# Transfer order in the head, x split by chunks, the place of one exponential, and a third PSUM bank for an output projection

## What was changed

In the head, SP issues after x tiles 0 to 3 first W_in, then x tiles 4 to 7, then (behind the clearing of `raw`) W_out and bias; ScalarE keeps the router's weights and decay. GpSimd stores the zero rows before its fifth `by_quarter` copy and behind the landing of W_out, from a row of `xnT` (batch 3), and VectorE waits for them before `tile_evac(12)`. `xb_hi` and `xb_lo` work in four chunks of 128x512, and `in_proj` waits chunk by chunk in its first quarter, for x and, in batch 0, for W_in. `logits(2)` moves behind `in_proj(0)`. ScalarE makes the exponential of decay ahead of its first square root. `out_proj` takes its bank from three, `p_y[0]`, `p_y[1]` and `p_tx`, by i % 3 over all 16 tiles i, and waits for `base` of tile i - 3.

```diff
--- before.py
+++ after.py
@@ -224,6 +224,7 @@
         p_tx = ps("p_tx")
         p_a, p_b = p_y[2], p_y[3]
         p_th = p_gu[2]
+        p_out = (p_y[0], p_y[1], p_tx)
 
         s_x = [sem(f"x_loaded{i}") for i in range(4)]
         s_x0 = [sem(f"x_first_loaded{i}") for i in range(4)]
@@ -401,8 +402,13 @@
 
             for t in range(4):
                 sp.dma_start(first4[:, t, :], tile_rows(x, t)).then_inc(s_x0[t], 16)
+            sp.dma_start(nat[0], w_in.rearrange("(j p) d -> p j d", p=P)).then_inc(s_nat[0], 16)
             for t in range(4, 8):
                 load_tile(t % 4, tile_rows(x, t))
+            sp.wait_ge(s_rawz, 1)
+            sp.dma_start(nat[1], w_out.rearrange("(j p) d -> p j d", p=P)).then_inc(s_nat[1], 16)
+            sp.dma_start(bias_b[:], bias.rearrange("(a n) -> a n", a=1).to_broadcast([P, D])
+                         ).then_inc(s_biasl, 16)
             for t in range(4):
                 store_xn(t)
             for t in range(8, TILES):
@@ -487,7 +493,7 @@
         @block.gpsimd
         def _(pool):
             g = nc.gpsimd
-            zrow = scan[:, 0, :]
+            zrow = xnT[:, B - 1, 0, :]
             g.memset(ident[:], 0.0).then_inc(s_pool0, 1)
             pool.wait_ge(s_pool0, 1)
             g.affine_select(out=ident[:], in_=ident[:], compare_op=ALU.not_equal, fill=1.0, base=0,
@@ -496,10 +502,6 @@
             g.memset(raw[:, 0, WW - D:WW], 0.0).then_inc(s_rawz, 1)
             g.memset(raw[:, 1, WW - D:WW], 0.0).then_inc(s_rawz, 1)
             pool.wait_ge(s_pool0, 2)
-            for dst in (xn_rows, out):
-                pool.dma_start(dst[T:ROWS, :].rearrange("(a p) d -> p a d", p=P),
-                               zrow.unsqueeze(1).to_broadcast([P, 4, D])).then_inc(s_zero, 16)
-
 
             tb = table[0:TABLE, :].rearrange("(b s) two -> b (s two)", s=P)
             for i, tile in enumerate((sg, h_sb)):
@@ -530,6 +532,11 @@
             g.memset(reset.rearrange("p (e i) -> p e i", i=TILES)[:, :, 0:1], 0.0).then_inc(s_reset, 1)
 
             for t in range(TILES):
+                if t == 4:
+                    pool.wait_ge(s_nat[1], 16)
+                    for dst in (xn_rows, out):
+                        pool.dma_start(dst[T:ROWS, :].rearrange("(a p) d -> p a d", p=P),
+                                       zrow.unsqueeze(1).to_broadcast([P, 4, D])).then_inc(s_zero, 16)
                 pool.wait_ge(s_xn, t + 1)
                 if t >= 4:
                     pool.wait_ge(s_xns[t % 4], 16 * (t // 4))
@@ -650,11 +657,6 @@
             a = nc.scalar
             act.dma_start(wg_nat, wg).then_inc(s_wgl, 16)
             act.dma_start(dec[:, 0, :], decay.rearrange("(p m) -> p m", m=DC)).then_inc(s_decl, 16)
-            act.dma_start(bias_b[:], bias.rearrange("(a n) -> a n", a=1).to_broadcast([P, D])
-                          ).then_inc(s_biasl, 16)
-            act.wait_ge(s_rawz, 1)
-            for i, w in ((0, w_in), (1, w_out)):
-                act.dma_start(nat[i], w.rearrange("(j p) d -> p j d", p=P)).then_inc(s_nat[i], 16)
 
             def copy(dst, src, scale=1.0):
                 return a.activation(dst, src, ACT.Copy, scale=scale)
@@ -737,7 +739,8 @@
                 act.wait_ge(s_xnT, TPB * (b + 1))
                 if b >= 1:
                     act.wait_ge(s_in, DC * b)
-                copy(xb[0], xnT[:, b]).then_inc(s_xbh, 1)
+                for c in range(DC):
+                    copy(xb[0][:, c, :], xnT[:, b, c, :]).then_inc(s_xbh, 1)
 
             def q(b, chunks=range(DC)):
                 for m in chunks:
@@ -753,6 +756,8 @@
                         act.wait_ge(s_out, TPB * b)
                     copy(st[0][:, m, :], scan[:, m, :]).then_inc(s_sth, 1)
 
+            act.wait_ge(s_decl, 16)
+            a.activation(dec[:, 1, :], dec[:, 0, :], ACT.Exp, scale=-1.0).then_inc(s_dece, 1)
             act.wait_ge(s_eps, 1)
             a.activation(unused[:], epst[:], ACT.Sqrt, bias=epst[:])
             normalise(0)
@@ -762,8 +767,6 @@
             xb_hi(0)
             wT_hi(0, 2)
             wT_hi(0, 3)
-            act.wait_ge(s_decl, 16)
-            a.activation(dec[:, 1, :], dec[:, 0, :], ACT.Exp, scale=-1.0).then_inc(s_dece, 1)
             normalise(4)
             normalise(6)
             act.wait_ge(s_dec, 3)
@@ -955,11 +958,14 @@
                 last.then_inc(s_cn, 1)
 
             def in_proj(b, tiles=()):
-                pe.wait_ge(s_xb, b + 1)
                 for m in range(DC):
                     if DC * b + m >= 2:
                         pe.wait_ge(s_q, DC * b + m - 1)
                     for c in range(DC):
+                        if m == 0:
+                            pe.wait_ge(s_xb, DC * b + c + 1)
+                        if m == 0 and b == 0:
+                            pe.wait_ge(s_wT, c + 1)
                         mm = three(p_gu[m % 2][:], [w[:, c, m::DC] for w in w_inT],
                                    [v[:, c, :] for v in xb], c == 0, c == DC - 1)
                     mm.then_inc(s_in, 1)
@@ -971,12 +977,15 @@
                         tile_T(tiles[2 * m - 1])
 
             def out_proj(b):
+                if b == 0:
+                    pe.wait_ge(s_xnT, TILES)
                 pe.wait_ge(s_st, DC * b + DC)
                 for t in range(TPB):
-                    if TPB * b + t >= 2:
-                        pe.wait_ge(s_base, TPB * b + t - 1)
+                    i = TPB * b + t
+                    if i >= 3:
+                        pe.wait_ge(s_base, i - 2)
                     for m in range(DC):
-                        mm = three(p_y[t % 2][:], [v[:, m, t * P:(t + 1) * P] for v in st],
+                        mm = three(p_out[i % 3][:], [v[:, m, t * P:(t + 1) * P] for v in st],
                                    [w[:, m, :] for w in w_outT], m == 0, m == DC - 1)
                     mm.then_inc(s_out, 1)
 
@@ -988,10 +997,8 @@
             w_T(0, 2)
             w_T(0, 3)
             logits(1)
-            logits(2)
-            pe.wait_ge(s_wT, DC)
             in_proj(0, range(4, 8))
-            for t in range(3, 8):
+            for t in range(2, 8):
                 logits(t)
             in_proj(1, range(8, 12))
             for t in (8, 10):
@@ -1105,7 +1112,7 @@
             def y_free(u, t):
                 if u == 0:
                     if t < 2:
-                        pe.wait_ge(s_base, TILES - 1 + t)
+                        pe.wait_ge(s_base, (TILES, TILES - 2)[t])
                     else:
                         pe.wait_ge(s_pos, 1)
                 elif u <= SH:
@@ -1202,6 +1209,8 @@
 
             def tile_evac(t):
                 dve.wait_ge(s_xnt, t + 1)
+                if t == TILES - TPB:
+                    dve.wait_ge(s_zero, 32)
                 v.tensor_copy(xnT[:, t // TPB, :, t % TPB * P:(t % TPB + 1) * P],
                               (p_tx, p_th)[t % 2][:].rearrange("p (c t) -> p c t", c=DC)
                               ).then_inc(s_xnT, 1)
@@ -1422,8 +1431,9 @@
                     ).then_inc(s_wT, 1)
 
             def xb_lo(b):
-                dve.wait_ge(s_xbh, b + 1)
-                low(xb[1], xnT[:, b], xb[0]).then_inc(s_xb, 1)
+                for c in range(DC):
+                    dve.wait_ge(s_xbh, DC * b + c + 1)
+                    low(xb[1][:, c, :], xnT[:, b, c, :], xb[0][:, c, :]).then_inc(s_xb, 1)
 
             def scans(b, parts=()):
                 for m in range(DC):
@@ -1444,7 +1454,7 @@
                 for t in range(TPB * b, TPB * (b + 1)):
                     dve.wait_ge(s_out, t + 1)
                     if t < 4:
-                        v.tensor_tensor(first4[:, t, :], p_y[t % 2][:], first4[:, t, :], ALU.add
+                        v.tensor_tensor(first4[:, t, :], p_out[t % 3][:], first4[:, t, :], ALU.add
                                         ).then_inc(s_base, 1)
                     else:
                         dve.wait_ge(s_x[t % 4], 16 * (TILES // 4 - 1 + t // 4))
@@ -1453,7 +1463,7 @@
                             dve.wait_ge(s_xnt, TILES)
                         if t >= 6:
                             dve.wait_ge(s_bst[t % 2], 16 * (t // 2 - 2))
-                        v.tensor_tensor(y_sb[2 + t % 2], p_y[t % 2][:], xring[:, t % 4, :], ALU.add
+                        v.tensor_tensor(y_sb[2 + t % 2], p_out[t % 3][:], xring[:, t % 4, :], ALU.add
                                         ).then_inc(s_base, 1)
                     for part in parts[t % TPB:t % TPB + 1]:
                         part()
@@ -1496,7 +1506,6 @@
 
                 return after_first, after_second, after_third
 
-            dve.wait_ge(s_zero, 32)
             scans(0, between(0))
             xb_lo(1)
             st_lo(0)
```

## The computation

```
attention:  projected = xn @ W_in.T
            d = sigmoid(decay)
            state = d * state + (1 - d) * projected[t]     # along the 512 steps of each batch
            result = states @ W_out.T + bias
ffn:        scores = softmax(xn @ wg_router.T)             # 32 experts
            6 largest per row, weights made to sum to 1
            routed = sum over the 6 of  w * (silu(r @ w_gate[e]) * (r @ w_up[e])) @ w_down[e]   # F = 352
            shared = (silu(xn @ ws_gate) * (xn @ ws_up)) @ ws_down                              # F = 704
```

## The kernel as it stood

| what | us |
|---|---|
| median of three runs | 1011.45 (1006.72 to 1017.74) |
| the profiled execution | 1009.97 |
| its span, first to last instruction | 1008.2 |
| PE busy | 945.2 (94%) |
| DVE, ACT, POOL busy | 641.1, 498.7, 521.4 |
| mean granted TensorE clock | 0.972 of full |

### One profiled run, no edit

How to read it: one execution, slowest core, us unless ns; L and a number is a source line. 1 busy time by engine, 2 the same in 40 slices (tenths; PEclk the granted TensorE clock), 3 DMA queues, 4 the chain that set the end, 5 groups by cost and what they waited for, 6 DMA issues and landing times.

```text
span 1008.2 us, 14037 instructions
## 1 busy us (share of the span) xinstructions
PE 945.2 (94%) x4595; PEld 846.6 (84%) x4596; DVE 641.1 (64%) x1071; ACT 498.7 (49%) x842; POOL 521.4 (52%) x408
## 2 busy tenths in 40 slices
PE   4999889999999599899999999999999999999992
PEld 4899767777887488799999999999999999998982
DVE  4878687434433275876677667766766766776650
ACT  4642242222221243765667566656756756666551
POOL 5310002777777522566657765665654655645441
PEclk9999989899999799999999999999999999999996
DMA  8505224230205249999898989998899999999842
GB/s 312 167 2 199 96 84 169 87 85 2 85 1 170 76 116 252 233 218 225 236 264 212 230 235 262 213 227 246 241 235 263 242 259 250 244 267 237 210 56 38
DMA packets 125834, 182.59 MB, mean 181 GB/s; under 512 B 19012, under 2 KB 72900, under 8 KB 125760
## 3 DMA queue, kind: packets, MB, share of 16 engines
q1 hardware_dynamic: 97664, 124.24, 39.9%
q0 software_dynamic: 26704, 55.01, 27.2%
q10 hardware_dynamic: 1392, 2.43, 0.7%
HBM read 114.21 MB, written 40.85 MB: 154 GB/s over the span
## 4 chain that ended last, share of the span: by engine, by line
PE 57%; POOL 13%; issue 10%; DVE 6%; DMA 6%; SPq 6%; ACT 1%; POOLq 0%; DVEq 0%; ACTq 0%
PE p_gu L946 10%; PE p_gu L947 10%; PE p_gu L948 10%; POOL slot_table L565 8%; PE p_y L946 6%; PE p_y L947 6%; PE p_y L948 6%; SPq L458 5%; DMA xnT<-xn_rows,ids 2%; PE p_gu L1026 2%; PE p_gu L1024 2%; DMA xnT<-xnT 2%; DMA raw<-L_attn_W_in 1%; POOL scratch L553 1%; POOL out L596 1%
## 5 line engine op out<-in xcount | busy, mean ns | idle before, releaser
L596 POOL DMA_INDIRECT out<-rows,ids x112 | 200.0, 1786 | 228.8 <-ACT rows L660 204.4
L947 PE MATMUL p_gu<-xT_lo,w_hi 128*128 128x512 f32 (+12 forms) x800 | 280.7, 351 | 0.9 <-issue 0.9
L946 PE MATMUL p_gu<-xT_hi,w_hi 128*128 128x512 f32 (+12 forms) x800 | 280.8, 351 | 0.5 <-issue 0.5
L948 PE MATMUL p_gu<-xT_hi,w_lo 128*128 128x512 f32 (+12 forms) x800 | 280.6, 351 | 0.2 <-issue 0.2
L582 POOL DMA_INDIRECT xnT<-xn_rows,ids x112 | 164.8, 1471 | 66.5 <-issue 33.3
L1193 DVE TENSOR_TENSOR w_lo<-raw,w_hi 128x1024 fp32r<-128x1024 f32 (+2 forms) x136 | 164.6, 1212 | 0.0
L946 PE MATMUL p_y<-w_hi,hT_hi 128*128 128x512 f32 (+1 forms) x384 | 154.0, 401 | 9.3 <-ACT rows L660 4.9
L946 PEld LDWEIGHTS p_gu<-xT_hi,w_hi 128*128 128x128 f32 x800 | 150.4, 188 | 13.0 <-issue 2.0
L947 PEld LDWEIGHTS p_gu<-xT_lo,w_hi 128*128 128x128 f32 x800 | 150.5, 188 | 11.4 <-issue 0.5
L948 PEld LDWEIGHTS p_gu<-xT_hi,w_lo 128*128 128x128 f32 x800 | 150.4, 188 | 8.6 <-issue 1.4
L948 PE MATMUL p_y<-w_hi,hT_lo 128*128 128x512 f32 (+1 forms) x384 | 152.3, 397 | 0.6 <-issue 0.6
(11 more groups left out here) (178 smaller groups left out, 1229.5 us busy)
## 6 DMA issues: line engine op xcount, KB each, us to landing
raw<-L_ffn_w_gate SPq DMA_DIRECT2D x32, 704.0 KB
raw<-L_ffn_w_up SPq DMA_DIRECT2D x32, 704.0 KB
xnT<-xnT SPq DMA_DIRECT2D x428, 48.0 KB
raw<-L_ffn_w_down SPq DMA_DIRECT2D x32, 512.0 KB
out<-rows SPq DMA_DIRECT2D x28, 256.0 KB, 2.1
xring<-L_attn_x SPq DMA_DIRECT2D x24, 256.0 KB
raw<-L_ffn_w_down SPq DMA_DIRECT2D x32, 192.0 KB
xnT<-xnT SPq DMA_DIRECT2D x84, 64.0 KB
```

What stands on the lines that cost most here:

```text
L596: pool.indirect_dma_start(out=out[:, :], in_=y_sb[t][0:n, :], in_offset=None, out_offset=bass.IndirectOffsetOnAxis(ap=ids[0:n, col:col + 1 ...
L946: t_.matmul(dst, stat[0], mov[0], start=first, stop=False)
L947: t_.matmul(dst, stat[0], mov[1], start=False, stop=False)
L948: return t_.matmul(dst, stat[1], mov[0], start=False, stop=last)
```

## A guess before measuring

The kernel was taken as one long chain, bound by what it waits for in the first 160 us, on TensorE and VectorE. Head 4.4 plus banks 6.9 gave 11.3 us below 1010.7, so 999.4 us; range 993 to 1007.

## Timing with the edit

Faster: a run takes 1.1% less time than it did.

| | us |
|---|---|
| the kernel before, median of 20 runs | 1011.3 (1006.7 to 1017.7) |
| the changed kernel, median of 20 runs beside them | 1000.25 (997.3 to 1005.7) |
| ratio | 0.9894, 95% interval 0.9874 to 0.9913 |
| profiled execution of the changed kernel | 998.22, span 996.4 (before: 1009.97, span 1008.2) |

The change gains 10.7 us (8.8 to 12.7). The prediction was 11.3 under 1010.7. The total is right.

What follows compares the result with a forecast made beforehand.

Steps and rivals of the forecast that it cites:

- W_in's transposes at 12.0 to 12.9: Head: W_in lands by 8.8, TensorE's readiness decides, transposes start there instead of 17.59; 4.7 to 5.6 us gained.
- Rival (d): Head: W_in lands at 15 or later, 2.5 us of the head gone, 1001.9 us; chance 0.08.
- The exponential delays std by up to 0.9: Head, ScalarE: decay lands at 5.25, std comes at 7.05, 0.9 us late; nothing late if landed by 4.3.
- Chunks 0.8 on VectorE: Head: splitting x in four chunks lets VectorE start its low part at once, gaining 0.8 us.
- q0 moves 5.5 to 6.4: Head: ScalarE's first q, at 32.33 before, comes at 26 or 27; 6.0 us taken.
- rival (a): Head: TensorE falls to 1.2 GHz, leaving 0.3 us of the head, banks 7.2; 1003.5 us; chance 0.15.
- logits(2) costs 1.1, the clock at tiles 6 and 7 0.5: Head, given back: logits(2) behind the projection costs 1.1 us; longer idle may drop the clock, 0 to 1.4, taken 0.5.
- Zero rows, bias and W_out at nothing: Later zero stores, bias and W_out are covered by slack; only W_out at over 21 us would cost anything.
- Banks, first stall: 4.2: Output projection 1: a third bank removes TensorE's 2.71 us wait; counts come at 108.85 instead of 113.05.
- Banks, third projection: 2.7: Output projection 2: VectorE's 2.71 us idle goes, x's low part starts at 140.7; 1.0 lost if low clock lasts.
- (b): Rival: the third bank brings nothing because VectorE is the limit, the head 4.4 us; 1006.3 us; chance 0.08.
- (c): Rival: more routing scatters run beside VectorE, each costing 0.4 us more; slower, 1021 us; chance 0.03.

Runs made afterwards that it cites:

- combined: The changed kernel with tile 12 and 13 stores ahead of ws_down, eleven warm matmuls before the shared experts and logits(2) early: 0.9829 of the kernel before, 994.75 us.
- exp_late: The changed kernel with decay's exponential back between the square roots; profiled span 997.1 us, first q at 25.06.
- after_again: The changed kernel itself, timed and profiled again: 0.9913 of the kernel before, 1003.08 us.
- logits_early: The changed kernel with logits(2) back ahead of the first input projection; no time given, first q to second input projection 17.4 us instead of 18.4.
- transfers_only: The kernel before with only the new order of transfers and the late zero rows: 0.9912 of the kernel before, 8.9 us gained.
- head_only: The changed kernel with the output projection on two banks as before: 0.9958 of the kernel before, 4.2 us gained.
- keep_warm: The changed kernel with eleven unused matmuls in TensorE's idle ahead of the shared experts: 0.991 (0.988 to 0.994) of the kernel before.
- the second timing: The changed kernel timed again in a later group beside the kernel before: 0.9913 (0.9883 to 0.9942).
- x_whole: The changed kernel with x split in one instruction per engine and awaited whole, as before; no time given, first q at 27.96 us.
- w_in_last: The changed kernel with W_in issued behind x tiles 4 to 7, W_out and bias; profiled span 1007.5 us.

## Looking back

### Why the prediction was right, and where it was not

- **"The question is what the chain waits for in the first 160 us."** Right. From slots to the end all kernels but combined took 838 to 841.
- **W_in's transposes at 12.0 to 12.9.** Right: 12.08, and TensorE's readiness decides, with W_in 2.4 us early. It landed at 9.7, not 8.8. Rival (d) did not come.
- **The exponential delays std by up to 0.9.** By 0.4: decay landed in 3.6, not 4.0. exp_late shows that it comes to nothing at q0.
- **Chunks 0.8 on VectorE; q0 moves 5.5 to 6.4.** By 7.3 in the profiled pair, by 6.7 as a mean (31.98 over three traces with the old head, 25.25 over the five with the new one complete). The step mis-sized is the pace. The sum moved W_in's transposes and took everything behind them as long as it was in the earlier trace rows, the first quarter of the projection with 5.0 us "at the slow pace". For q0 the transposes count, for VectorE's work hangs on them: the first eight took 1.98, and now 1.11. The quarter took 3.3, but q0 does not wait for it, as the prediction said; that TensorE was done sooner shows in the idle of the next item. It is rival (a) with its sign turned: the new order did change the clock in the head, upward. The missing idle is not the whole cause, for in after_again, logits_early and transfers_only the first eight took 1.90 to 1.92 with no idle in front, and 1.66 in head_only; what decides it is open.
- **logits(2) costs 1.1, the clock at tiles 6 and 7 0.5.** The logits were right (1.0, logits_early). The idle there grew from 1.08 to 3.52, not to 2.0, since the faster projection was done sooner; the clock fell behind it, as the 0.77 and 0.63 of the next matmuls say, yet q0 to in1 grew by only 0.7 in four of five traces. In the fifth, after_again, it grew by 2.8: that one looks like rival (a). Mean of the net: in1 moved 5.6 (49.6 to 44.0) where 4.4 stood.
- **Zero rows, bias and W_out at nothing.** Right: W_out landed at 15.7, the stores were issued from there to 17.3, and no wait of VectorE for the zeros shows up. Issuing them took 0.82 and 0.77, beside VectorE's low part of x, against 1.00 and 0.82 before.
- **Banks, first stall: 4.2.** 3.2. The 2.71 went to 0.19; two tiles then wait for stores (1.64 and 1.34 on VectorE), as foreseen, before q(3).
- **Banks, third projection: 2.7, with 1.0 lost "if the clock stays down a little longer".** The 2.7 shrank to 2.3, and 1.7 were given back behind it. This is the step that failed. The sum moved VectorE's low part of x 2.7 sooner and asked only whether TensorE would be *late* for it. It had tile 11 run "slowly from 137.28 to 142.6"; behind a stall of 2.16 instead of 4.88 it ran at full pace, in 3.0 instead of 5.3. So TensorE was *early*: tile 11 ended at 129.4, the low part at 132.0. The 2.70 of idle between them cost nothing themselves, but the clock fell in them, and the experts' first matmuls paid for it. keep_warm shows 1.4 of the 1.7, and the count of slow matmuls in the other traces goes with the loss.
- **The banks are wrong if the stretch from in1 to gate shortens by less than 6.** In the profiled pair it went from 95.85 to 88.67, by 7.2, which by this sign is right; the means give 5.3. The test was too short as well: it ended just ahead of the stretch that gave 1.7 back.
- **Rivals.** (b), banks at nothing: no, 3.1 and 4.1, both intervals off zero. The Trainium skill's page "TensorE: Matmul & The Clock Gate", section "HAM oscillation — how this bites in real kernels", had PSUM double-buffering bring no further gain in its kernel; here a third bank did bring some, though 1.7 of the 5.5 that the two stalls gave went to the clock. (c), scatters beside VectorE: no, 1.078 against 1.072.

- **0.62 faster, 0.35 within 1%.** The ratio lies just beyond the bound, with 0.9913 at the end of its interval; the second timing, 0.9913, lies just inside. A forecast of 11 us, so near the bound, could not say more.

The milestones add up to 5.6 + 3.6 = 9.2, the times say 10.7 (8.8 to 12.7) and 8.8 (5.9 to 11.8), and both hold it. By the milestones, the forecast of 11.3 hit because 1.2 too little for the head met 3.3 too much for the banks, and that the two errors had opposite signs is luck. Where the 1.5 us between the milestones and the first time lie stays open: most programs have one trace, and the two of the changed kernel show how far one may lie from another.

### What to carry to other kernels

A stall that is taken away is not gone until one has looked at what its engine now waits for, and whether it comes out of that wait at full clock: price both, too early and too late. Ask for every stretch on TensorE in which of its two paces it will run once the idle in front of it is gone, for here that moved single stretches by 0.7 to 3 us, as much as a wait. Where a part is worth under 1%, one trace of each kernel misleads; take the same stretch from every kernel that shares its code, and let the waits in the rows of before, whoever caused them, name the next edit: the 5 us store stood there all along.

### What the runs showed of the hardware

- The same program, profiled twice, differed by 7.0 us in its span, 4.1 of them by the first output projection. From 43 to 54 TensorE was busy throughout in both, and the granted clock was 0.68 and then 1.00 in the one, 0.50 and then 0.67 in the other.
- Behind the idle of 2.70 us ahead of the shared experts the clock fell in all nine traces that have it, at once or up to three matmuls later, and stayed low for 6 to 14 matmuls of 128x512 (6 in changed, 14 in logits_early). Ten bf16 matmuls in that idle kept it at 1.00 (keep_warm).
- A VectorE instruction on 128x2 took 1.09 instead of 0.16 when GpSimd's copy of 128x512 had started 0.02 us before it. The Trainium skill's page "SBUF — State Buffer", section "SBUF: two separate sides", says that a VectorE operation with two SBUF inputs and a GpSimd operation that reads SBUF lock each other out for the whole instruction; the trace agrees, down to an instruction of two elements a partition. In x_whole that makes the head 1.2 us later; for tiles 6 and 7 it costs 0.9 in every trace.
- 1 MB issued at 2.67 behind 1 MB of x landed in 7.0 (the changed kernel); issued behind 3.25 MB, beside stores, in 12.6 (w_in_last). A 2 KB transfer beside them took 3.6.
